# Wide attention with a turned value product and 16-bit sums of added key blocks

### What is the reference?

```python
# HEADS = 16, DIM_HEAD = 64, INNER = 1024, DIM = 128
q = (xn @ Wq).reshape(b, n, HEADS, DIM_HEAD).transpose(0, 2, 1, 3) * scale
kv = cn @ Wkv
k, v = (kv[..., :DIM_HEAD], kv[..., DIM_HEAD:])
attn = softmax(einsum('bhid,bjd->bhij', q, k))
out = einsum('bhij,bjd->bhid', attn, v).transpose(0, 2, 1, 3).reshape(b, n, INNER) @ Wo
ff = xn @ Wff1
h, gate = (ff[..., :FF_INNER], ff[..., FF_INNER:])
out = out + silu(gate) * h @ Wff2
```

### What does the change do?

The value product is turned: the float32 values are the loaded matrix (64 columns), the float32 weights are streamed, and the two heads go to the lower and the upper 64 rows of a bank, so the result needs no turning back. The sums of the weights are made apart: GpSimd adds the four key blocks, writes the low half of the added block in 16 bits, and TensorE multiplies both 16-bit halves by matrices of ones. VectorE takes the reciprocal of the sums in 128x256 and multiplies. The queries of a pair are made once, not in two copies; ScalarE writes each half of them to both 64-row halves (four copies for one), and the maxima of two query tiles are two matmuls of 64 rows each. Two closing rounds of the loop give way to a tail written out.

```diff
+        VX = sb("VX", [P, NK, XD])
...
+        FIRST_Q_BANK = (0, 7)
+        FF_BANK = (0, 0, 2, 0)
 
         QUERIES, KEYS_ = range(2)
 
 
         KEY_QUERY, QUERY_KEY0, QUERY_KEY1 = range(3)
+
+        def q_bank(c):
+
+            return 5 if c == 1 else 0
+
+        def value_bank(c):
+
+            return 1 if c == NP - 1 else 5
...
             def wide_q(c):
 
-                pe.wait_ge(sig["ql"], c)
-                for n in range(2):
-                    h = 2 * c + n
-                    ins = mm(bank(0, n * S, S), weight("xq")[:, h * P:h * P + P], XNT[:], start=True, stop=True)
-                ins.then_inc(sig["xq_ps"], 1)
+                if c > 1:
+                    pe.wait_ge(sig["ql"], 1 if c == 2 else c)
+                mm(bank(q_bank(c), 0, S), weight("xq")[:, c * P:c * P + P], XNT[:], start=True, stop=True).then_inc(sig["xq_ps"], 1)
 
             def wide_max(c, m):
 
                 n = 4 * c + (m if c else FIRST_MAXIMA.index(m))
-                if n < 2:
-                    pe.wait_ge(sig["qh0"], 1)
+                if c:
+                    pe.wait_ge(sig["qh"], c + 1)
+                elif m < NT:
+                    pe.wait_ge(sig["qh" if m else "qh0"], 1)
                 else:
-                    pe.wait_ge(sig["qh"], c + 1)
+                    pe.wait_ge(sig["qb"], m - NT + 1)
+                if n >= 2:
                     pe.wait_ge(sig["xmax"], n - 1)
                 mm(bank(1 + n % 2 if n else 3), QHI[:, c, m * P:m * P + P], KHL[:], start=True, stop=True).then_inc(sig["xmx_ps"], 1)
 
+            def wide_max_pair(c, m):
+
+                n = 4 * c + m
+                pe.wait_ge(sig["qh"], c + 1)
+                pe.wait_ge(sig["xmax"], n)
+                for k, keys in enumerate((KHL, KHX)):
+                    rows_ = slice(XD * k, XD * k + XD)
+                    mm(bank(1 + (n + k) % 2), QHI[rows_, c, (m + k) * P:(m + k) * P + P], keys[rows_, :], start=True, stop=True).then_inc(
+                        sig["xmx_ps"], 1)
...
-            def wide_weigh(c, head):
-                if head == 0:
-                    pe.wait_ge(sig["xlo"], c + 1)
-                    pe.wait_ge(sig["xlo_pool"], c + 1)
-                    if c:
-                        pe.wait_ge(sig["ox"], c)
-                px = PX[:, c % 2].rearrange("p k n -> p (k n)")
-                for m in (2 * head, 2 * head + 1):
-                    o = bank(5, m * 65, 65)
-                    for kt in range(NK):
-                        for part in (0, 1):
-                            w_ = halves(px, part)[:, kt * 512 + m * P:kt * 512 + m * P + P]
-                            mm(o, w_, V65[:, 0, kt, :], start=kt == 0 and part == 0, stop=False)
-                            ins = mm(o[:, 0:XD], w_, V65[:, 1, kt, 0:XD], start=False, stop=kt == NK - 1 and part == 1)
-                if head:
-                    ins.then_inc(sig["pvx_ps"], 1)
-
-            def wide_out_transpose(c):
-                pe.wait_ge(sig["ox"], c + 1)
-                pe.wait_ge(sig["row"], min(c + 3, NP))
-                for t in range(NT):
-                    ins = tr(bank(6, t * P, P), OX[:, c % 2, t], ident[:])
-                ins.then_inc(sig["oT_ps"], 1)
+            def wide_weigh(c):
+
+                pe.wait_ge(sig["px"], NK * c + NK)
+                if 0 < c < NP - 1:
+                    pe.wait_ge(sig["oT"], c)
+                for kt in range(NK):
+                    for h in range(2):
+                        ins = mm(PS[h * XD:(h + 1) * XD, value_bank(c), 0:S], VX[:, kt, :], PX[:, c % 2, kt, h * S:h * S + S],
+                                 start=kt == 0, stop=kt == NK - 1, skip_group_check=True)
+                ins.then_inc(sig["pvx_ps"], 1)
+
+            def wide_sums(c):
+
+                pe.wait_ge(sig["xsum"], c + 1)
+                for part, one in enumerate((ONE16[:, 0].bitcast(BF16), ONE16[:, 1])):
+                    for h in range(2):
+                        ins = mm(PS[h * XD:(h + 1) * XD, value_bank(c), S:2 * S], one, halves(XS[:, c % 2], part)[:, h * S:h * S + S],
+                                 start=part == 0, stop=part == 1, skip_group_check=True)
+                ins.then_inc(sig["den_ps"], 1)
...
             keep_warm("wide")
             first_wide_q(1)
+            wide_q(1)
             for m in FIRST_MAXIMA[2:]:
                 wide_max(0, m)
-            wide_q(1)
             wide_row(0)
-            for c in range(NP + 2):
+            for c in range(NP):
+                if c == 0:
+                    wide_scores(0, 0)
+                    wide_scores(0, 1)
                 if c + 1 < NP:
-                    wide_max(c + 1, 0)
-                    wide_max(c + 1, 1)
-                if c < NP:
+                    wide_max_pair(c + 1, 0)
+                if c:
                     wide_scores(c, 0)
                     wide_scores(c, 1)
                 if c + 2 < NP:
                     wide_q(c + 2)
-                elif c + 2 < NP + 4:
+                else:
                     wide_ff(c + 2 - NP)
+                wide_scores(c, 2)
+                wide_scores(c, 3)
                 if c + 1 < NP:
-                    wide_max(c + 1, 2)
-                    wide_max(c + 1, 3)
-                if c < NP:
-                    wide_scores(c, 2)
-                    wide_scores(c, 3)
-                if 2 <= c:
-                    wide_out_transpose(c - 2)
-                if 1 <= c <= NP:
-                    wide_weigh(c - 1, 0)
+                    wide_max_pair(c + 1, 2)
+                else:
+                    wide_ff(2)
+                if c:
+                    wide_weigh(c - 1)
+                if c:
+                    wide_sums(c - 1)
                 if c + 1 < NP:
                     wide_row(c + 1)
-                if 1 <= c <= NP:
-                    wide_weigh(c - 1, 1)
-                if 2 <= c:
+                if c >= 2:
                     wide_out(c - 2)
-                if c >= NP:
-                    wide_ff_out(c - NP)
+            wide_weigh(NP - 1)
+            wide_ff(3)
+            wide_sums(NP - 1)
+            wide_ff_out(0)
+            wide_ff_out(1)
+            wide_out(NP - 2)
             wide_ff_out(2)
-            pe.wait_ge(sig["ff"], FFC)
-            for t in range(NT):
-                ins = mm(bank(7, t * P, P), FF[:, 3, t * P:t * P + P], weight("ff2")[:, 3 * P:4 * P], start=False, stop=t == NT - 1,
-                         skip_group_check=True)
-                ins.then_inc(sig["y_ps"], 1)
+            wide_ff_out(3)
+            wide_out(NP - 1)
...
+            def high_half(c, h, k, part, name):
+
+                for to in range(2):
+                    f(QHI[to * XD:(to + 1) * XD, c, h * S + part.start:h * S + part.stop], PS[h * XD:(h + 1) * XD, k, part], ACT.Copy).then_inc(
+                        *did(name if to else None))
...
             def wide_high(c):
                 act.wait_ge(sig["xq_ps"], c)
-                f(QHI[:, c, :], bank(0), ACT.Copy).then_inc(*did("qh"))
+                for h in range(2):
+                    high_half(c, h, q_bank(c), slice(0, S), "qh" if h else None)
...
+                    act.wait_ge(sig["xadd"], c - 1)
...
+            def wide_sums(c):
+
+                if c >= 2:
+                    pool.wait_ge(sig["den_ps"], c - 1)
+                pool.wait_ge(sig["px"], NK * c + 2)
+                g_.tensor_tensor(XS[:, c % 2], PX[:, c % 2, 0], PX[:, c % 2, 1], ALU.add).then_inc(*did())
+                for kt in range(2, NK):
+                    settle()
+                    pool.wait_ge(sig["px"], NK * c + kt + 1)
+                    g_.tensor_tensor(XS[:, c % 2], XS[:, c % 2], PX[:, c % 2, kt], ALU.add).then_inc(*did("xadd" if kt == NK - 1 else None))
+                settle()
+                g_.tensor_tensor(halves(XS[:, c % 2], 1), XS[:, c % 2], halves(XS[:, c % 2], 0), ALU.subtract).then_inc(*did("xsum"))
+
             for c in range(NP):
-                pool.wait_ge(sig["px"], NK * c + NK)
-                a = PX[:, c % 2].rearrange("p k n -> p (k n)")[:, 1024:2048]
-                g_.tensor_tensor(halves(a, 1), a, halves(a, 0), ALU.subtract).then_inc(*did("xlo_pool"))
+                wide_sums(c)
...
-                v.tensor_copy(V65[:, 0, :, 0:XD], vps).then_inc(*did())
-                settle()
-                v.tensor_tensor(V65[:, 1, :, 0:XD], vps, V65[:, 0, :, 0:XD], ALU.subtract).then_inc(*did("xkv"))
+                v.tensor_copy(VX[:], vps).then_inc(*did("xkv"))
...
+            def low_halves(c, k, part, name):
+
+                for h in range(2):
+                    a = slice(h * S + part.start, h * S + part.stop)
+                    v.tensor_tensor(QX[64:128, c, a], PS[h * XD:(h + 1) * XD, k, part], QHI[h * XD:(h + 1) * XD, c, a], ALU.subtract).then_inc(
+                        *did(name if h else None))
...
-            def wide_low_weights(c):
-                dve.wait_ge(sig["px"], NK * c + 2)
```

(150 more changed lines are left out.)

2 lines of the change are left out of this document (removed).

### What did one profiled run look like?

How to read it: one execution, slowest core, us unless ns; L and a number is a source line. 1 busy time by engine, 2 the same in 40 slices (tenths; PEclk the granted TensorE clock), 3 DMA queues, 4 the chain that set the end, 5 groups by cost and what they waited for, 6 DMA issues and landing times.

```text
span 228.5 us, 5074 instructions; the slowest of 8 cores (225.0 to 228.5 us)
## 1 busy us (share of the span) xinstructions
PE 189.6 (83%) x2086; PEld 134.9 (59%) x2086; DVE 149.8 (66%) x372; ACT 80.6 (35%) x154; POOL 62.0 (27%) x85
## 2 busy tenths in 40 slices
PE   5696988788988567897797676999999999799992
PEld 3384664445533454554575442777676798689892
DVE  7589446567675666765337649899999864362363
ACT  3045472515403622324321155546664631010000
POOL 8974238797100010000001103433212340100001
PEclk9997699999997999999859999999999999799999
DMA  5899991000000000000000000000000000000000
GB/s 110 237 261 340 353 321 46 3 0 4 3 0 0 1 0 3 3 0 0 0 3 3 0 0 0 3 3 4 0 3 0 4 3 0 3 0 0 0 3 23
DMA packets 2039, 9.94 MB, mean 44 GB/s; under 512 B 224, under 2 KB 864, under 8 KB 1760
## 3 DMA queue, kind: packets, MB, share of 16 engines
q1 hardware_dynamic: 2016, 9.61, 14.0%
HBM read 9.48 MB, written 0.13 MB: 42 GB/s over the span
## 4 chain that ended last, share of the span: by engine, by line
PE 53%; DVE 28%; ACT 8%; issue 4%; DMA 3%; POOL 2%; SPq 1%; POOLq 0%; DVEq 0%; ACTq 0%
PE PS L887 6%; DVE NMW L1728 5%; PE PS L474 4%; DMA R<-in_rows 3%; DVE NMP L1366 3%; PE PS L782 3%; PE PS L737 2%; PE PS L555 2%; PE PS L902 2%; PE PS L783 2%; PE PS L448 2%; DVE K L1331 2%; PE PS L797 2%; PE PS L478 2%; PE PS L748 2%
## 5 line engine op out<-in xcount | busy, mean ns | idle before, releaser
L1274 POOL TENSOR_TENSOR AREA<-AREA 128x1024 f16<-128x1024 f32 x8 | 16.8, 2096 | 42.5 <-ACT AREA L1093 42.5
L1093 ACT ACTIVATE AREA<-PS,LN_LIFT 128x512 f32<-128x512 f32 x32 | 20.3, 684 | 15.2 <-PE PS L768 15.2
L1155 POOL TENSOR_TENSOR SM<-SM,powm 128x1 f32<-128x1 f32 (+2 forms) x12 | 7.3, 610 | 62.8 <-DVE SM L1302 62.8
L930 ACT ACTIVATE AREA<-PS,LN_LIFT 128x512 f32<-128x512 f32 (+1 forms) x24 | 15.0, 632 | 23.0 <-PE PS L452 16.9
L1728 DVE TENSOR_REDUCE NMW<-PS 128x1 f16<-128x512 f32 x32 | 20.8, 688 | 2.1 <-PE PS L748 1.8
L402 PE MATMUL PS<-identb 128*128 128x128 bf16 x224 | 17.4, 239 | 2.7 <-POOL identb L1142 2.1
L1733 DVE TENSOR_TENSOR AREA<-AREA 128x1024 f16<-128x1024 f32 x8 | 19.0, 2369 | 0.2
L1366 DVE TENSOR_REDUCE NMP<-PS 128x4 f16<-128x512 f32 (+2 forms) x24 | 14.1, 626 | 6.6 <-PE PS L419 6.4
L402 PEld LDWEIGHTS PS<-identb 128*128 128x128 bf16 x224 | 15.6, 109 | 4.4 <-POOL identb L1142 2.1
L782 PE MATMUL PS<-V,AREA 128*128 128x65 f16 x256 | 17.5, 192 | 0.0
L783 PE MATMUL PS<-V,AREA 128*128 128x64 f16 x256 | 17.5, 194 | 0.0
(11 more groups left out here) (303 smaller groups left out, 410.2 us busy)
## 6 DMA issues: line engine op xcount, KB each, us to landing
W<-in_w SPq DMA_DIRECT2D x1, 3460.0 KB, 28.8
W<-in_w SPq DMA_DIRECT2D x1, 2400.0 KB, 19.3
AREA<-in_convrows SPq DMA_DIRECT2D x1, 768.0 KB, 12.5
AREA<-in_w SPq DMA_DIRECT2D x1, 512.0 KB, 9.2
R<-in_rows SPq DMA_DIRECT2D x1, 512.0 KB, 10.4
W<-in_w SPq DMA_DIRECT2D x1, 416.0 KB, 12.3
W<-in_w SPq DMA_DIRECT2D x1, 259.0 KB, 8.1
W<-in_w SPq DMA_DIRECT2D x1, 256.0 KB, 2.8
```

The lines of the kernel that those rows point to most:

```text
L930: f(PN[:, n % RING, 0:HG * nq], bank(4 + n % 2, 0, HG * nq), func, scale=scale, bias=bias).then_inc(*did("p"))
L1093: f(PX[:, c % 2, kt, :], bank(3 + (NK * c + kt) % 2), ACT.Exp, scale=float(XD) ** -0.5, bias=LN_LIFT[:]).then_inc(*did("px"))
L1274: g_.tensor_tensor(halves(a, 1), a, halves(a, 0), ALU.subtract).then_inc(*did("xlo_pool"))
```

### What were the times without the change?

| what | value |
|---|---|
| time, median of 2 runs | 229.95 us (229.72 to 230.19) |
| profiled execution | 230.3 us, span of its slowest core 228.5 us |
| PE busy | 189.6 us (83%) |
| DVE busy | 149.8 us (66%) |
| ACT busy | 80.6 us (35%) |
| POOL busy | 62.0 us (27%) |
| value product, L782 and L783 | 17.5 us busy each, 256 matmuls each |
| low weights on DVE, L1733 | 19.0 us busy, 8 operations |
| low weights on POOL, L1274 | 16.8 us busy, 8 operations |
| 156 to 164 us: PE / DVE / ACT / POOL busy of 8.00 us | 7.75 / 7.46 / 5.07 / 1.90 |

### What was expected?

It took TensorE and VectorE together to bound the wide attention, with VectorE setting the changed round at 6.05 us; six rounds saving 5.0 us, first round about 1 and tail about 1 made 7 us less: 223.0 us, range 217.5 to 229.0.

### What happened to the run time?

Run time went down by 1.5%.

The changed kernel took 227.57 us (median of 11 runs, 226.35 to 229.08) against 230.64 us for the kernel before on the same chips (10 runs). The ratio is 0.9851, with a 95% interval of 0.9815 to 0.9886: about 3 us, a good 1%, where 7 us had been forecast.

The account below looks back on a forecast made before the run.

Parts of the forecast that it names:

- the work moved off VectorE: Wide attention round: low weights, 2.37 us in the mean, leave VectorE; a reciprocal, its product and two low halves come.
- the reciprocal of 128x256: VectorE in each wide attention round: added operation, estimated at 1.75 us from 0.954 us for one of 128x128.
- The two low halves of the queries: VectorE in each wide attention round: estimated at 0.85 us, from 0.69 us for 512 columns.
- neighbouring halves of the array overlap: Value product on TensorE: neighbouring column groups overlap, so 16 records of 256 float32 columns cost 1.7 us.
- The forecast's strongest way to slower: Wide rounds: no overlap, value product 3.4 us, TensorE rounds 7.6 us, kernel near 236 us; chance of slower 0.11.
- VectorE as the bound of the round: Wide attention round: VectorE 5.6 us of work plus about 0.45 us waiting for maxima, a round of 6.05 us.
- TensorE's sum: Wide attention round: TensorE's work after the change, value product of 1.7 us included, put at 5.4 us.
- six rounds at 0.83 us less, 5.0 in all: Wide attention loop: six rounds, each 0.83 us shorter than 6.89 us, save 5.0 us together.
- about 1 us from the first round: First round of the wide attention: without the low weights it saves about 1 us.
- about 1 us from the tail: Tail behind the wide rounds: ordered anew and without two empty rounds, it saves about 1 us.

### Why was the prediction wrong?

The direction was right and the size was not: 7 us forecast, about 3 measured, 227.57 us inside the stated range of 217.5 to 229.0.

The wide attention is a loop over eight pairs of heads. Each pair has one row of maxima, and a round is the time from one such row to the next: rounds 0 to 6, with a stretch ahead of the first row and a tail behind the last.

**The main cause of what was measured.** The change shortens each steady round (3 to 5) from 6.89 to 6.21 us, and the forecast counted that gain, taken as 0.83 us, six times instead of three. Part of it is given back in the first two rounds, where TensorE falls to half clock twice on every core. From the last normalised query tile to the residual the middle core went from 67.4 to 64.3 us, as much as the whole kernel gained. With idle matmuls (matmuls whose results nobody reads) in the waits of these two rounds the clock stayed at 1.00 and the same stretch took 62.13 us. The first fall costs this stretch 1.55 us (round 0: 7.50 us, 5.95 with the clock at full), the second 0.94 us (round 1: 7.44 on cores that have it, 6.50 on three cores that escaped it in a kernel with the reciprocal made for 8 columns only, whose other cores had 7.44).

**Right: the work moved off VectorE.** VectorE's share of the 16-bit low halves of the weights (2.37 us a round in the mean) left, and the reciprocal of 128x256 that came took 1.757 us, where 1.75 had been estimated from one of 128x128. The two low halves of the queries took 0.88 us, against 0.85.

**Right: neighbouring halves of the array overlap.** This was read from records of 32 columns that cost half of a full one. The sixteen records of the value product took 1.88 us, near the 1.7 forecast. With the halves one after the other instead of by turns the product took 2.79 us, the steady round 7.12 and the kernel 235.36 (one run, 231.23 for the kernel before there). The forecast's strongest way to slower, no overlap and rounds of 7.6 us, had 236 us, which does not follow from it: six rounds 0.7 us longer make about 234.

**Wrong: VectorE as the bound of the round.** The forecast was 6.05 us for a round by VectorE, 5.4 by TensorE, and it went by the first. The 6.21 us measured are near it by luck, for another reason: the chain of a round is TensorE's from end to end. The product made 0.91 us longer made the round 0.91 longer, and 1.55 us less of VectorE's reciprocal left it at 6.21. TensorE's sum was 0.8 short. The value product took 1.88 us for 1.7; of the parts that the forecast didn't spell out, the scores took 2.1 where eight records of 0.22 make 1.7, the output product 0.64 where it took 0.53 before, and the two pairs of maxima 0.64 where two records make 0.43. Outside the value product that is about 0.1 us more for the first record of a group, six times a round, as read from the chain.

**Wrong: six rounds at 0.83 us less, 5.0 in all.** The forecast took one round of 6.89 us for six. Only rounds 3 to 5 are of that length; rounds 1, 2 and 6 are 6.08, 6.36 and 6.73 long, so the six together had 39.8 us and not 41.3. After the change they take 38.7. Against the undisturbed core 0 of before that is 1.1 us less, not 5.0: 1.5 us is the count of rounds, 0.9 is 6.21 for 6.06 (6.89 less 0.83) six times, 0.2 the last round at 6.40, and 1.2 is round 1 at 7.44.

**Wrong: about 1 us from the first round.** Up to the first row the change gains 0.98 us as hoped. But round 0 itself, 6.61 us on core 0 of before, became 7.5, and the two together lose all but 0.07 us. The forecast looked at the work of the engines there and not at TensorE's waits: in the 2 us ahead of the copy of the first row TensorE is busy 0.73 us, against 1.45 before. That these longer waits are what makes every core fall is not shown by itself; before, with 1.45 on cores with and without the fall alike, six of the eight cores fell too, two of them ahead of this place. Core 0, whose trace the forecast read, is one of the two without that fall, and the other six ran 1.5 us or more longer through this stretch. But core 0 lost the clock later, some 4 us behind the residual, and took 35.1 us from there to the end where the six took 33.4. So core 0 gives 65.9 - 64.3 = 1.5 us in the stretch and 1.7 behind it, the middle core 3.1 and nothing: either way the change is worth about 3 us.

**Not foreseen: the postponed normalisation.** VectorE's normalisation of the residual was moved into round 1, where it stands beside GpSimd's additions and takes 1.99 us instead of 0.72. The Trainium skill, "SBUF — State Buffer", "Who interferes with whom", has VectorE and GpSimd share a pair of ports, which for some VectorE instructions, `tensor_scalar` among them, one engine holds for its whole instruction while the other blocks; the longer duration agrees. It costs 0.51 us of round 1 when the clock is full (6.50 us with it there, 5.99 without), and nothing when it is half, for then TensorE ends last. Put back alone, it left the kernel at 228.18 us, and round 1 at 7.4 on the four cores with the fall.

**Wrong in size: about 1 us from the tail.** It gained 0.33 us, 14.55 to 14.22. The last product of the feed-forward, the ScalarE and VectorE operations on it and a full reciprocal of 1.76 us stand in a line at the end of the chain. With the reciprocal made for 8 columns only, the tail took 13.21 us.

**A fall that is avoided can come later.** Filling the waits and putting the normalisation back took this stretch to 61.65 us on every core, 2.7 less than the change, yet the kernel took 226.56 us, ratio 0.9857 (0.9807 to 0.9907), hardly apart from the change's 0.9851. On seven of the eight cores the clock then fell some 4 us behind the residual, which cost 1.3 to 1.7 us and happened on no core of the changed kernel. So only 1.0 to 1.3 us of the 2.7 is left on these seven, about what the interval can't part.

**What stays open.** Why the fall behind the residual comes on some cores and not on others is not known. Ahead of this stretch cores spend 6.8 to 23.9 us at half clock, in a pattern that differs from core to core and run to run in code that is the same, and the slowest core sets the time. Which part of the change, the value product, the low weights or the paired maxima, gives how much of the 0.68 us a round wasn't run apart; that it comes from the chain leaving ScalarE and VectorE is read from the two traces.

### What carries over to other kernels?

- Time each round of a loop, on several cores, before one of them is multiplied. Here three of seven rounds had the length that was read, and the profiled core was one of two without a clock fall.
- A change that shortens the work around a wait can leave TensorE idler ahead of the next dense piece, and the clock then takes back what was won. Look at the busy time ahead of each dense piece; idle matmuls into a free bank, placed where TensorE waits anyhow, held the clock at 1.00, and where it did not wait they cost their own length (0.5 us for eight and the way around them). Then look further on: seven of eight cores kept at full clock here fell 60 us later and paid back half.
- Two causes in one round can hide each other. Undoing one of them at a time showed 0.4 us and, on the cores that kept the fall, nothing; their prices, 0.94 and 0.51 us, came only from cores that happened to lack one.

### What did the runs show of the hardware?

The two maxima of a pair, which use the lower and the upper 64 rows of the array, start and end together (timeline of TensorE, changed kernel, core 0):

```profile
157.25 0.39 PE L766 MATMUL PS<-KHL,AREA 64*128 64x512 f16 x1
157.25 0.39 PE L766 MATMUL PS<-KHX,AREA 64*128 64x512 f16 x1
```

Matmuls in different column halves overlap over a short run of instructions only: by turns sixteen records took 1.88 us, eight and eight 2.79, where no overlap at all would be 16 x 0.22 = 3.5. With the halves one after the other, records of the sums (L803), which stand behind the whole product in the program, start among its last ones (core 0):

```profile
158.46 2.21 PE L794 MATMUL PS<-AREA,VX 128*64 128x256 f32 x13
160.30 0.30 PE L803 MATMUL PS<-VP,ONE 128*64 128x256 bf16 x1
160.51 0.38 PE L794 MATMUL PS<-AREA,VX 128*64 128x256 f32 x1
160.52 0.30 PE L803 MATMUL PS<-VP,ONE 128*64 128x256 f16 x1
160.73 0.59 PE L794 MATMUL PS<-AREA,VX 128*64 128x256 f32 x2
```

The Trainium skill, "TensorE: Matmul & The Clock Gate", Part 3, "The mechanism", has matmuls start and end strictly in the order of the program. That order matters fits the 1.88 and 2.79 us; but here a record of the sums starts at 160.30, before records of the product at 160.51 and 160.73 that precede it in the program, and the measurement decides.

The fall of the clock isn't fixed by the program: in one and the same execution, with the same instructions on every core, three of eight cores kept 1.00 in round 1 with the short reciprocal and five did not; with the normalisation put back it was four and four.
